# Attention kernel: one block of half-width products per head pair, and softmax denominators from four 32-column parts of TensorE's array

## The chip, the cores and the metric

The kernel runs on one core of one Trainium2 chip. The metric is the device time of the whole program in microseconds (us). Five engines work side by side, each through its own queue in order: TensorE (PE, matrix products into PSUM), VectorE (DVE), ScalarE (ACT), GpSimd (POOL) and SyncE (SP, which only issues DMAs here). They wait for each other on semaphores.

## The reference, cut to what is computed

```python
xn = _layernorm(x)                                    # x: 16 sequences x 512 tokens x 256, float32
# attention on xn, 16 heads of 64
h   = layernorm(xn) * ln_scale + ln_bias
c_q = h @ w_down_q.T ; c_kv = h @ w_down_kv.T         # 256 -> 128
q, k, v = c_q @ w_up_q.T, c_kv @ w_up_k.T, c_kv @ w_up_v.T     # 128 -> 16 x 64
q, k = rope(q), rope(k)
attn = softmax(q @ k.T / 8)                           # per head, 512 x 512
attention = (attn @ v) @ w_out.T + xn
# mixture of 8 experts on xn: each expert takes its 1024 best tokens still free
norm = layer_norm(xn) * ln_g + ln_b
expert lists = balanced_assignment(norm @ centroids.T)
ffn = routed + gelu(layer_norm(routed) @ w1[e] + b1[e]) @ w2[e] + b2[e]
out = x + attention + ffn
```

Only float32 results count; the top-k inside the attention of the original is not returned.

## The kernel before

The program has three stages: a layer norm stage that also computes the expert scores, the attention stage (197 to about 3040 us of the profiled span), and the expert stage. Only the attention stage is changed.

**Tiling.** The stage takes the 16 sequences one after the other, in a loop over 8 couples of sequences (`each_pair`, the last couple is written out). A sequence has 8 pairs of heads (`PAIRS`, index `p`; `g` counts pairs over all sequences). The 512 keys are 4 tiles of 128 (`TQ`, index `kt`). In split precision each projection is three products (`mm3`, L431 to L433, a high and a low part of each operand).

**A pair on TensorE.** `maxima` (L491, four groups j = 0..3, two query tiles of one head each) computes scores of the next pair with queries on partitions; VectorE takes their row maxima (`reduce`, L859) from the one buffer `mb`. `maxima_rows` (L496) transposes those maxima. `scores` (L508, L509) computes key tile `kt` against all queries, both heads, with the maxima folded in; ScalarE turns it into `probs` (`exps`, L675). `times_v` (L519) multiplies by V: each head is a product with 64 output columns, and head 0 and head 1 go to partitions 0 to 63 and 64 to 127 of `po`. `denominators` (L529) multiplies the same `probs` by 64 columns of ones into `xb`, so that every row of a half holds the sums of its head. `project` (L431 to L433) makes qA, qB, kA, kB (queries and keys and their rotation partners) of pair p + 2, also in `xb`. `out_pair` (L544) is the output projection.

**A pair on the others.** VectorE multiplies the projections by cos and sin (`rotate`, L867), GpSimd adds them (`sum_q` L986, `sum_k` L993), ScalarE rounds them to the high part (`rounded`, L658 to L662, and `rounded_k`, L667), VectorE and GpSimd subtract for the low part (`k_rest` L850, VectorE's `q_rest` L855, GpSimd's `q_rest` L979). VectorE also transposes the denominators in 32x32 blocks (`den_rows`, L881), takes reciprocals (L885), transposes them back (L887), and normalises the output (L894). The tile `xb` is used in the fixed order of `x_order`; a use may start when `x_read` says that the one before was read.

**Routing beside it.** While attention runs, the expert lists are found by a search: VectorE counts, and GpSimd adds the counts over partitions (`sum_partitions`, L1000, a library function), once in each of the first 13 of every 16 pairs. There is none in the last two sequences. So a couple of sequences has an even one with routing in all 8 pairs, and an odd one with routing in pairs 0 to 4.

**Order.** The order on each engine is written out by hand in its `body`. TensorE runs `times_v` and `denominators` of the pair before, scattered over the current pair: tiles 0 and 1, then scores, then the denominators, then tile 2, then tile 3. After pair 7 it does `out_pair` 0 to 5, then the last pair's products, then `out_pair` 6 and 7.

## Time and profile before

| | us |
|---|---|
| median of 3 runs | 3528.72 (3524.98 to 3530.72) |
| the profiled execution's own time | 3519.53 |
| its span, first to last instruction | 3517.5 |
| TensorE busy (products) | 3150.4, 90% |
| VectorE busy | 2330.2, 66% |
| ScalarE busy | 1471.8, 42% |
| GpSimd busy, as recorded | 977.2, 28% |
| mean granted TensorE clock | 0.968 of full speed |

The profiler records each instruction with start and length. An engine's idle time is put down to what ended it ("<-ACT at_kA L662": the ScalarE instruction of line 662); "issue" means that the profile shows nothing it waited for. "128*64" behind an operation is rows by columns of the array, "128x512" the shape it works on.

### The profile page before, as it was taken

The page shows a single profiled execution, that of the slowest core. Times are in us where ns is not written, and L with a number is a line of the kernel's source. Part 1 is how long each engine was busy: PE and PEld are TensorE (multiplying, and loading weights), DVE is VectorE, ACT ScalarE, POOL GpSimd, SP SyncE. Part 2 cuts the span into 40 slices and gives each one's busy share as a digit, 9 for nine tenths or more (in the row PEclk, how much of TensorE's full clock was granted, in tenths as well). Part 3 has the DMA queues.
Part 4 walks back from the last instruction along what each step waited for, and adds up shares of the span by engine and source line. Part 5 has one row for each costly group of instructions (what it writes and reads, how often), then busy time and mean ns, then how long its engine had stood idle before and what let it go on. Part 6 is the DMA issues. An engine that isn't in the chain of part 4 may idle for free. (4 is left out here: it accounts for less than half of the span.)

```text
span 3517.5 us, 42077 instructions
## 1 busy us (share of the span) xinstructions
PE 3150.4 (90%) x13308; PEld 1782.4 (51%) x13308; DVE 2330.2 (66%) x3435; ACT 1471.8 (42%) x1959; POOL 977.2 (28%) x780
## 2 busy tenths in 40 slices
PE   4589998999999989999999899999999999698888
PEld 1244544454545444545454545454545454387777
DVE  4468585858575858585858576858585747366655
ACT  3444453535344535453535353535344444132222
POOL 2222221212131212221312131312221434354543
PEclk8689999999999999999999999999999999899999
DMA  6300000000000000000000000000000000323231
GB/s 221 131 1 7 13 7 13 7 13 7 13 7 13 7 13 7 13 7 13 7 13 7 13 7 13 7 13 7 13 7 12 7 13 1 93 81 104 79 105 37
DMA packets 77835, 100.94 MB, mean 29 GB/s; under 512 B 16688, under 2 KB 60592, under 8 KB 77360
## 3 DMA queue, kind: packets, MB, share of 16 engines
q1 hardware_dynamic: 67248, 72.97, 6.3%
q0 software_dynamic: 10368, 25.21, 2.2%
q8 instruction: 117, 1.92, 0.2%
q14 instruction: 102, 0.84, 0.1%
HBM read 64.57 MB, written 33.59 MB: 28 GB/s over the span
## 5 line engine op out<-in xcount | busy, mean ns | idle before, releaser
L675 ACT ACTIVATE at_probs<-at_ring 128x1024 f32<-128x1024 f32 x512 | 523.8, 1023 | 725.8 <-PE at_ring L509 722.7
L859 DVE TENSOR_REDUCE at_mx<-at_maxima 128x2 f32<-128x1024 f32 x512 | 621.0, 1213 | 47.0 <-PE at_maxima L491 34.2
L519 PE MATMUL at_out<-at_probs,at_V 128*64 128x512 f32 x2048 | 520.6, 610 | 11.3 <-DVE at_oT L894 11.3
L491 PE MATMUL at_maxima<-at_kA,at_qC 128*128 128x512 f32 x1024 | 379.6, 452 | 103.9 <-DVE at_kA L850 61.2
L529 PE MATMUL at_mixed<-at_probs,ones 128*64 128x512 f32 x2048 | 466.9, 598 | 0.0
L850 DVE TENSOR_TENSOR at_kA<-at_kr,at_kA 64x512 fp32r<-64x512 f32 x256 | 206.5, 806 | 335.4 <-ACT at_kA L662 325.2
L508 PE MATMUL at_ring<-at_qC,at_kA 128*128 128x512 f32 x1024 | 421.9, 412 | 1.4 <-ACT at_V L685 0.3
L986 POOL TENSOR_TENSOR at_qr<-at_rot 128x512 f32<-128x512 f32 x128 | 162.6, 1271 | 922.0 <-issue 604.4
L509 PE MATMUL at_ring<-at_qD,at_kB 72*128 72x512 f32 x1024 | 407.9, 398 | 0.0
L491 PEld LDWEIGHTS at_maxima<-at_kA,at_qC 128*128 128x128 f32 x1024 | 157.2, 191 | 453.6 <-DVE at_mx L859 226.5
L979 POOL TENSOR_TENSOR at_qD<-at_qr,at_qC 64x512 fp32r<-64x512 f32 x128 | 210.3, 1643 | 511.8 <-ACT at_kA L662 511.6
L881 DVE STREAM_TRANSPOSE at_den_t<-at_mixed 128x512 f32<-128x512 f32 x128 | 91.8, 717 | 386.1 <-PE at_mixed L529 384.0
L658 ACT CAST at_qC<-at_qr 64x512 fp32r<-64x512 f32 x256 | 158.0, 617 | 341.1 <-POOL at_qr L986 334.9
L529 PEld LDWEIGHTS at_mixed<-at_probs,ones 128*64 128x64 f32 x2048 | 137.1, 136 | 269.1 <-issue 269.1
L508 PEld LDWEIGHTS at_ring<-at_qC,at_kA 128*128 128x128 f32 x1024 | 194.8, 190 | 146.0 <-DVE at_qD L873 64.2
L544 PE MATMUL at_maxima<-at_wo,at_oT 128*128 128x256 f32 x1024 | 240.1, 394 | 30.2 <-DVE at_qD L873 30.2
L1240 PE MATMUL ff_ps_o<-ff_w,ff_hh 128*128 128x256 f32 x1536 | 210.5, 288 | 43.4 <-DVE ff_hh L1318 43.4
L685 ACT COPY at_V<-at_ring 128x1024 f32<-128x1024 f32 x64 | 64.9, 1015 | 430.6 <-PE at_ring L433 430.6
L544 PEld LDWEIGHTS at_maxima<-at_wo,at_oT 128*128 128x128 f32 x1024 | 196.6, 196 | 79.3 <-DVE at_qD L873 35.4
L1240 PEld LDWEIGHTS ff_ps_o<-ff_w,ff_hh 128*128 128x128 f32 x1536 | 201.9, 192 | 59.3 <-DVE ff_hh L1318 51.4
L519 PEld LDWEIGHTS at_out<-at_probs,at_V 128*64 128x64 f32 x2048 | 115.7, 135 | 222.1 <-issue 178.3
L509 PEld LDWEIGHTS at_ring<-at_qD,at_kB 72*128 72x128 f32 x1024 | 195.4, 191 | 39.4
(162 smaller groups left out, 4829.1 us busy)
## 6 DMA issues: line engine op xcount, KB each, us to landing
rows_scratch<-ln_zb SPq DMA_DIRECT2D x16, 1024.0 KB, 8.5
at_zr<-rows_scratch SPq DMA_DIRECT2D x32, 512.0 KB, 3.4
ff_raw<-in_w SPq DMA_DIRECT2D x16, 1024.0 KB, 8.2
ln_x<-in_x SPq DMA_DIRECT2D x16, 512.0 KB, 3.9
rows_scratch<-at_zr SPq DMA_DIRECT2D x16, 512.0 KB, 3.0
raw_wq<-in_wq SPq DMA_DIRECT2D x1, 1024.0 KB
raw_wk<-in_wk SPq DMA_DIRECT2D x1, 1024.0 KB
at_wo<-in_woT SPq DMA_DIRECT2D x1, 1024.0 KB
```

Of the source, the lines that this page charges most:

```text
L491: last = T.matmul(mb[:, i], qC[:, par, head, q * P:(q + 1) * P], kA[:, par, head], start=True, stop=True)
L508: T.matmul(slot[:, head], kA[:, par, head, keys], qC[:, par, head], start=True, stop=False)
L509: last = T.matmul(slot[:, head], kB[0:DH + MROWS, par, head, keys], qD[0:DH + MROWS, par, head], start=False, stop=True)
L519: last = T.matmul(po[head * DH:(head + 1) * DH], V[:, kt, h * DH:(h + 1) * DH], probs[:, p % 2, kt, head], start=(kt == 0), stop=(kt == TQ ...
L529: last = T.matmul(xb[head * DH:(head + 1) * DH], t["ones"][:, 0:DH], probs[:, p % 2, kt, head], start=(kt == 0), stop=(kt == TQ - 1))
L544: last = T.matmul(mb[:, q // 2, (q % 2) * D:(q % 2 + 1) * D], oT[:, p, q * P:(q + 1) * P], wo[:, p], start=(p == 0 and q % 2 == 0), stop=( ...
L675: A.activation(probs[:, p % 2, kt], ring[ring_local(b, "S", p, kt) % 2][:], ACT.Exp, scale=SCALE).then_inc(ring_read, 1)
L850: V_.tensor_tensor(kA[o, par, head], kr[s], kA[s, par, head].bitcast(F32), ALU.subtract).then_inc(alo_ready, 1)
L859: V_.tensor_reduce(mx[:, 2 * j:2 * j + 2], mb[:], AX.X, ALU.max, negate=True).then_inc(m_read, 1)
L979: G.tensor_tensor(qD[0:DH, p % 2, 0], qr[0:DH], qC[0:DH, p % 2, 0].bitcast(F32), ALU.subtract).then_inc(qlo_ready, 1)
L986: G.tensor_tensor(qr[:], rot[:, 0], rot[:, 1], ALU.add).then_inc(qr_ready, 1)
L1240: last = T.matmul(acc(q), xx, ww, start=(f == 0 and m == 0 and q % 2 == 0), stop=(f == NF - 1 and m == 2), skip_group_check=True)
```

## The change

A pair's products with V and ones now stand together at the end of the same pair's turn, as one block: `times_v` tiles 0 to 2, `denominators`, `times_v` tile 3. So TensorE changes between full width and narrower parts once per pair instead of four times. `denominators` uses four parts of 32 columns: part q = 2 head + j takes key tiles j and j + 2 of its head, so even and odd tiles are summed apart. After VectorE's transpose a new product `den_halves` with a constant 0/1 matrix `halves` (16 columns of `den_t`) adds the two parts of each head and spreads the sum; VectorE takes the reciprocals straight from its PSUM result. It is a new use "sum" of `xb`, between "den" and qA of the next pair. ScalarE rounds all of the next pair before the first exponential, VectorE does both `k_rest` and `q_rest` ahead of the denominators, and its `normalise` moves up to behind the second row maximum. All eight `out_pair` now follow in a row, with the last `den_halves` before the fourth.

```diff
             for p in range(PAIRS):
-                order += [("den", p - 1)] if p else []
+                order += [("sum", p - 1)] if p else []
                 order += [(w, p + 2) for w in ("qA", "qB", "kA", "kB")] if p + 2 < PAIRS or kind != "odd_last" else []
                 order += [("list", j) for j in range(2) if LIST_AT.get((kind, j)) == p]
-            return order + [("den", PAIRS - 1)]
+                order += [("den", p)]
+            return order + [("sum", PAIRS - 1)]
...
-                for kt in range(TQ):
+                for half in range(TQ // 2):
                     for head in range(2):
-                        last = T.matmul(xb[head * DH:(head + 1) * DH], t["ones"][:, 0:DH], probs[:, p % 2, kt, head],
-                                        start=(kt == 0), stop=(kt == TQ - 1))
+                        for j in range(2):
+                            q = 2 * head + j
+                            last = T.matmul(xb[32 * q:32 * q + 32], t["ones"][:, 0:32], probs[:, p % 2, 2 * half + j, head],
+                                            start=(half == 0), stop=(half == TQ // 2 - 1))
                 last.then_inc(x_full, 1)
+
+            def den_halves(xs, p):
+
+                pe.wait_ge(x_read, x_at(xs, ("den", p)) + 1)
+                T.matmul(xb[:, 0:S // 32], t["halves"][:], den_t[:, ::32], start=True, stop=True).then_inc(x_full, 1)
...
+                    for kt in range(TQ - 1):
+                        times_v(b, g, p, kt)
+                    denominators(b, xs, p)
+                    times_v(b, g, p, TQ - 1)
...
-                for p in range(PAIRS - 2):
-                    out_pair(b, p)
-                for kt in range(TQ - 1):
-                    times_v(b, g, PAIRS - 1, kt)
-                denominators(b, xs, PAIRS - 1)
-                times_v(b, g, PAIRS - 1, TQ - 1)
-                for p in (PAIRS - 2, PAIRS - 1):
+                for p in range(PAIRS):
+                    if p == 3:
+                        den_halves(xs, PAIRS - 1)
                     out_pair(b, p)
...
                     if nxt:
                         rounded(g + 1, p + 1, 0, done)
+                        rounded(g + 1, p + 1, 1, None)
+                        rounded_k(p + 1)
                     exps(b, g, p, 0)
-                    if nxt:
-                        rounded(g + 1, p + 1, 1, None)
                     exps(b, g, p, 1)
-                    if nxt:
-                        rounded_k(p + 1)
...
-                dve.wait_ge(x_read, x_at(xs, ("den", p)) + 1)
-                V_.reciprocal(rec_col[:], den_t[:, ::32]).then_inc(rec_step, 1)
-                dve.wait_ge(rec_step, 2 * g + 1)
+                dve.wait_ge(x_full, x_at(xs, ("sum", p)) + 1)
+                V_.reciprocal(rec_col[:], xb[:, 0:S // 32]).then_inc(x_read, 1)
+                dve.wait_ge(x_read, x_at(xs, ("sum", p)) + 1)
                 V_.transpose(rec[:], rec_col[:].unsqueeze(2).broadcast_to([P, S // 32, 32])).then_inc(rec_step, 1)
...
+        "halves": ((p[:, None] // DH == p[None, :] // DH) & (p[:, None] % 32 == p[None, :] % 32)).astype(np.float32),
```

Where the block of narrow products stands on TensorE, from the transpose of one pair's maxima on. Before, with the first and last rows of the groups between (in the new file the same instructions stand one line further down):

```order
L496 MATMUL at_maxima<-ident,at_mx 8x128
L519 MATMUL at_out<-at_probs,at_V 64x512 x4
...
L508 MATMUL at_ring<-at_qC,at_kA 128x512
...
L529 MATMUL at_mixed<-at_probs,ones 64x512 x8
...
L491 MATMUL at_maxima<-at_kA,at_qC 128x512 x2
...
L431 MATMUL at_mixed<-at_cl,at_wq 128x512
...
L519 MATMUL at_out<-at_probs,at_V 64x512 x2
```

Now:

```order
L497 MATMUL at_maxima<-ident,at_mx 8x128
L520 MATMUL at_out<-at_probs,at_V 64x512 x4
...
L520 MATMUL at_out<-at_probs,at_V 64x512 x2
...
L532 MATMUL at_mixed<-at_probs,ones 32x512 x8
L520 MATMUL at_out<-at_probs,at_V 64x512 x2
...
L509 MATMUL at_ring<-at_qC,at_kA 128x512
...
L492 MATMUL at_maxima<-at_kA,at_qC 128x512 x2
L538 REGISTER_ALU
L539 MATMUL at_mixed<-at_den_t,halves 128x16
L470 REGISTER_ALU
L432 MATMUL at_mixed<-at_cl,at_wq 128x512
```

The products with V and ones stand ahead of the scores in one block, and the small product L539 stands between the first maxima and the first projection.

On VectorE, from the start of a pair's turn to its second projection, before:

```order
L850 TENSOR_TENSOR at_kA<-at_kr,at_kA 64x512
L878 REGISTER_ALU
L881 STREAM_TRANSPOSE at_den_t<-at_mixed 128x512
L858 ISA
L859 TENSOR_REDUCE at_mx<-at_maxima 128x2
L849 REGISTER_ALU
L850 TENSOR_TENSOR at_kA<-at_kr,at_kA 64x512
...
L867 TENSOR_TENSOR at_rot<-at_mixed,at_cos 128x512
L885 RECIPROCAL at_rec_col<-at_den_t 128x16
L886 ISA
L887 STREAM_TRANSPOSE at_rec<-at_rec_col 128x512
```

Now:

```order
L848 TENSOR_TENSOR at_kA<-at_kr,at_kA 64x512
L847 REGISTER_ALU
L848 TENSOR_TENSOR at_kA<-at_kr,at_kA 64x512
L853 TENSOR_TENSOR at_qD<-at_qr,at_qC 64x512
L876 REGISTER_ALU
L879 STREAM_TRANSPOSE at_den_t<-at_mixed 128x512
L856 ISA
L857 TENSOR_REDUCE at_mx<-at_maxima 128x2
L882 REGISTER_ALU
L883 RECIPROCAL at_rec_col<-at_mixed 128x16
L885 STREAM_TRANSPOSE at_rec<-at_rec_col 128x512
...
L865 TENSOR_TENSOR at_rot<-at_mixed,at_cos 128x512
```

Both subtractions for the keys and the one for the queries now stand ahead of the first transpose and the first row maximum, and the reciprocals ahead of the first rotation.

## Rows read from the trace of the kernel before

**Rows 1.** one window over the attention stage: length, busy time per engine, granted clock, DMA

```profile
197.00:3040.00 2843.00, 2655.41 (x10560) 1379.22 (x10559) 1963.19 (x2872) 1273.05 (x1667) 705.62 (x564) 0.99 0.03 9
```

**Rows 2.** timeline, GpSimd, two pairs with routing: start, length, operation, idle before it

```profile
417.82 1.78 POOL L979 TENSOR_TENSOR at_qD<-at_qr,at_qC 64x512 fp32r<-64x512 f32 x1 [0.75 <-ACT at_kA L662]
...
425.50 0.49 POOL L1000 PARTITION_ALL_REDUCE at_rt_tot<-at_rt_cnt  x1 [5.90 <-DVE at_qD L855]
...
433.18 1.26 POOL L986 TENSOR_TENSOR at_qr<-at_rot 128x512 f32<-128x512 f32 x1 [7.18 <-issue]
...
436.42 1.78 POOL L979 TENSOR_TENSOR at_qD<-at_qr,at_qC 64x512 fp32r<-64x512 f32 x1 [0.75 <-ACT at_kA L662]
```

**Rows 3.** one line, L1000: its two kinds of instructions, ns min/median/max, first and last start

```profile
L1000 POOLq MODIFY_POOL_CONFIG  x182: 1/4/12, 205.8 to 2603.1; - x182
L1000 POOL PARTITION_ALL_REDUCE at_rt_tot<-at_rt_cnt x91: 401/487/871, 211.7 to 2608.7; - x91
```

**Rows 4.** timeline, TensorE, last sequence, no routing: transposes L496, four pairs apart

```profile
2911.46 0.27 PE L496 MATMUL at_maxima<-ident,at_mx 128*8 128x128 f32 x1
...
2984.16 0.27 PE L496 MATMUL at_maxima<-ident,at_mx 128*8 128x128 f32 x1
```

**Rows 5.** groups by line: count, busy us, mean ns of one, idle before

```profile
L859 DVE TENSOR_REDUCE at_mx<-at_maxima 128x2 f32<-128x1024 f32 x512 | 621.0, 1213 | 47.0 <-PE at_maxima L491 34.2
...
L529 PE MATMUL at_mixed<-at_probs,ones 128*64 128x512 f32 x2048 | 466.9, 598 | 0.0
...
L867 DVE TENSOR_TENSOR at_rot<-at_mixed,at_cos 128x512 f32<-128x512 f32 x256 | 177.1, 692 | 29.8 <-PE at_mixed L433 21.7
```

**Rows 6.** timeline, TensorE: blocks of half-width products, and what follows one

```profile
410.42 1.94 PE L519 MATMUL at_out<-at_probs,at_V 128*64 128x512 f32 x8 [0.17 <-DVE at_oT L894]
...
425.56 1.08 PE L519 MATMUL at_out<-at_probs,at_V 128*64 128x512 f32 x4
...
426.57 0.72 PE L491 MATMUL at_maxima<-at_kA,at_qC 128*128 128x512 f32 x2
...
427.13 0.40 PE L508 MATMUL at_ring<-at_qC,at_kA 128*128 128x512 f32 x1
...
427.37 0.40 PE L509 MATMUL at_ring<-at_qD,at_kB 72*128 72x512 f32 x1
```

**Rows 7.** timeline, three engines: a pair's start, from the key cast to the reciprocals

```profile
417.13 0.62 ACT L662 CAST at_kA<-at_kr 64x512 fp32r<-64x512 f32 x1
...
417.78 0.69 DVE L850 TENSOR_TENSOR at_kA<-at_kr,at_kA 64x512 fp32r<-64x512 f32 x1 [3.40 <-ACT at_kA L662]
...
418.49 0.72 DVE L881 STREAM_TRANSPOSE at_den_t<-at_mixed 128x512 f32<-128x512 f32 x1
...
419.27 0.50 PE L431 MATMUL at_mixed<-at_cl,at_wq 128*128 128x512 f32 x1
...
419.29 1.23 DVE L859 TENSOR_REDUCE at_mx<-at_maxima 128x2 f32<-128x1024 f32 x1
...
422.20 0.71 DVE L887 STREAM_TRANSPOSE at_rec<-at_rec_col 128x512 f32<-128x512 f32 x1
```

**Rows 8.** timeline, GpSimd: first and last pair of one sequence, first of the next

```profile
561.56 1.79 POOL L979 TENSOR_TENSOR at_qD<-at_qr,at_qC 64x512 fp32r<-64x512 f32 x1 [32.39 <-ACT at_kA L662]
...
693.89 1.78 POOL L979 TENSOR_TENSOR at_qD<-at_qr,at_qC 64x512 fp32r<-64x512 f32 x1 [0.75 <-ACT at_kA L662]
...
739.24 1.78 POOL L979 TENSOR_TENSOR at_qD<-at_qr,at_qC 64x512 fp32r<-64x512 f32 x1 [27.83 <-ACT at_kA L662]
```

**Rows 9.** timeline, TensorE: last pair's transpose L496 and the end of a sequence

```profile
526.84 0.27 PE L496 MATMUL at_maxima<-ident,at_mx 128*8 128x128 f32 x1
...
529.13 10.63 PE L544 MATMUL at_maxima<-at_wo,at_oT 128*128 128x256 f32 x48 [2.01 <-DVE at_qD L873]
...
546.70 3.87 PE L544 MATMUL at_maxima<-at_wo,at_oT 128*128 128x256 f32 x16
```

**Rows 10.** timeline, TensorE: transpose L496 of the last pair of a routed sequence

```profile
705.20 0.27 PE L496 MATMUL at_maxima<-ident,at_mx 128*8 128x128 f32 x1
```

More of the change, by code:

```diff
@@ L554, in body @@
                     g = PAIRS * b + p
-                    prev = (b, g - 1, p - 1)
                     ahead = not last or p + 2 < PAIRS
@@ L565, in mxs @@
                             maxima(g + 1, p + 1, j, b)
-                    if p:
-                        times_v(*prev, 0)
-                        times_v(*prev, 1)
                     scores(b, g, p, 0)
                     scores(b, g, p, 1)
+                    mxs(0)
                     if p:
-                        denominators(b, xs, p - 1)
-                    mxs(0)
+                        den_halves(xs, p - 1)
                     proj("qA")
-                    if p:
-                        times_v(*prev, 2)
                     mxs(1)
+                    scores(b, g, p, 2)
                     proj("qB")
-                    scores(b, g, p, 2)
                     mxs(2)
+                    scores(b, g, p, 3)
                     proj("kA")
-                    if p:
-                        times_v(*prev, 3)
                     mxs(3)
-                    scores(b, g, p, 3)
                     proj("kB")
@@ L883, in reciprocals @@
             def reciprocals(xs, g, p):
-                dve.wait_ge(x_read, x_at(xs, ("den", p)) + 1)
-                V_.reciprocal(rec_col[:], den_t[:, ::32]).then_inc(rec_step, 1)
-                dve.wait_ge(rec_step, 2 * g + 1)
+                dve.wait_ge(x_full, x_at(xs, ("sum", p)) + 1)
+                V_.reciprocal(rec_col[:], xb[:, 0:S // 32]).then_inc(x_read, 1)
+                dve.wait_ge(x_read, x_at(xs, ("sum", p)) + 1)
                 V_.transpose(rec[:], rec_col[:].unsqueeze(2).broadcast_to([P, S // 32, 32])).then_inc(rec_step, 1)
             def normalise(b, last, g, p):
-                dve.wait_ge(rec_step, 2 * g + 2)
+                dve.wait_ge(rec_step, g + 1)
                 dve.wait_ge(pv_full, g + 1 + PV0)
@@ L914, in body @@
                         k_rest(g + 1, p + 1, 0)
+                        k_rest(g + 1, p + 1, 1)
+                        q_rest(g + 1, p + 1)
                     if p:
@@ L917, in body @@
                     red(0)
-                    if nxt:
-                        k_rest(g + 1, p + 1, 1)
-                    turn("qA")
                     if p:
                         reciprocals(xs, g - 1, p - 1)
+                    turn("qA")
                     red(1)
+                    if p:
+                        normalise(b, last, g - 1, p - 1)
                     turn("qB")
-                    if nxt:
-                        q_rest(g + 1, p + 1)
                     red(2)
@@ L929, in body @@
                     red(3)
-                    if p:
-                        normalise(b, last, g - 1, p - 1)
                     turn("kB")
@@ L1359, in build @@
             "ones": sb("ones", [P, P]),
+            "halves": sb("halves", [P, P]),
             "ffn_g": sb("ffn_g", [P, KD]),
@@ L1390, in _ @@
                     (t["ones"][:], a["ones"]),
+                    (t["halves"][:], a["halves"]),
                     (t["ffn_g"][:], a["ffn_g"]),
```

## Prediction, made before the changed kernel was run

> **What bounds the kernel now.** I first read one window over the attention stage: TensorE is busy for 2655 of 2843 us, 93%, at a granted clock of 0.99 [rows 1]. By that view alone every microsecond taken from TensorE is a microsecond won. So I then read GpSimd's own timeline, though the page calls it idle most of the time. Between two starts of its query subtraction (417.82 and 436.42) lie 18.60 us [rows 2]: the subtraction 1.78, then 5.90 before L1000, L1000 itself 0.49, then 7.18 before the query sum, two sums of 1.26 each, and 0.75 until ScalarE has cast the keys. That adds up to 18.6 with nothing left over. The two gaps are the point. The profile gives one to "issue" and one to VectorE's L855, but neither fits a wait: what the query sum needs (projection qB read) was there long before, and the counts for L1000 are made at the start of the pair's turn. They stand only around the 91 library calls, and each call is accompanied by two changes of GpSimd's configuration [rows 3]. I take them as GpSimd's own time for entering and leaving the library function, about 13.5 us a call. So in a pair with routing GpSimd is as full as TensorE. Of 128 pairs 91 are such.
>
> Without routing, in the last sequence, four pairs take 2984.16 - 2911.46 = 72.7 us, 18.18 each [rows 4]. There TensorE sets the pace. So two engines have nearly the same period, 18.5 (GpSimd, where there is routing) and 18.2 (TensorE, elsewhere), and the change shortens only the second.
>
> **TensorE's work in a pair, changed.** The denominators take 466.9 us in 128 pairs, 3.65 each [rows 5]. A block with one tile of V takes 1.08, one with two tiles 1.94, so a tile is 0.86 [rows 6]; a block of four tiles of ones follows the same rate. Two 64-column products thus run fully beside each other, since eight of them cost what four tiles cost. If four 32-column products do the same, denominators cost half, 1.83 at most and 1.72 by the 0.86. Lower bound 1.72, upper bound 3.65 (no more than two at a time). I take the lower one: the only row on packing shows no loss from one part to two.
>
> A change of width costs too: the one-tile block starts at 425.56 and the maxima behind it at 426.57, 0.15 more than its 0.86, and the two maxima products take 0.56 where two full-width products take 2 x 0.24 [rows 6]. With about 0.1 ahead of the block that is 0.3 a block. Four blocks become one: 0.9 less. This agrees with the Trainium skill, page "TensorEngine Tiling (Array Packing)", section "Key Properties", by which a change of the tiling mode drains the array; the new change between 64 and 32 columns inside the block is of that kind, too.
>
> The small product (128 rows, 16 columns) has its nearest row in the transpose L496, 0.27 us [rows 4]; a restarted full-width product, 0.50 [rows 7], is the upper end. It lies beside the first row maximum (1.21) and costs nothing as long as that covers it.
>
> TensorE's pair is then: scores 4 x 0.94, maxima 4 x 0.47, projections 4 x 0.70 (four, two and three products of 0.235 [rows 6]), transpose 0.15, V 3.4, denominators 1.72, width changes 0.3, small product 0.2: 14.2 us instead of about 17.
>
> **The new hand-overs.** In exchange there is a chain that did not exist. I walk a pair with K = the end of the key sum L993 (417.06 in [rows 7], by the cast at 417.13), with steps taken from these rows. Before: key cast ends K + 0.69, VectorE's first key subtraction K + 0.72 to 1.41, maxima from K + 1.46, denominators' transpose K + 1.43, first row maximum K + 2.2 [rows 7]. Now VectorE has the second key subtraction ahead of the transpose, and ScalarE's casts (0.62 each, three more) give it at K + 2.6; so: subtractions until 3.95, transpose until 4.69, first maximum 4.69 to 5.90, reciprocal to 6.16 (the small product runs from 4.75), and only then projection qA on TensorE, since it overwrites `xb`: 6.22 to 7.18, beside the transpose back (0.71 [rows 7]). TensorE stands still for 2.5 us before the small product and 1.0 after it. Then maxima, rotations and row maxima alternate as before, with a row maximum of 1.21, a rotation of 0.69 [rows 5], and each waiting for the other engine: row maxima end at 9.1, 11.7 and 13.8, the transpose L496 stands at 13.9, last rotation at 14.5, V and denominators from 14.0 to 19.3, the next pair's two scores to 21.2, its maxima to 21.9.
>
> With routing the next K comes at 18.5. The last rotation (14.5) is needed by the key sum at 17.2: 2.7 to spare. The next first row maximum can start at 18.5 + 4.69 = 23.2, and TensorE's maxima are done at 21.9: 1.3 to spare. So GpSimd keeps its 18.5 and **the gain in these pairs is nothing**; TensorE's saved 3 us turns into idle time. Without routing the period is from one first row maximum (4.69) to the next possible one (21.9 + 0.05): 17.3 instead of 18.18, 0.9 less. Bounds: the wait before qA grows with each hand-over I under-cost; at the upper end it eats the 0.9.
>
> **The end of a sequence.** Before, from L496 of pair 7 to the output projection 529.13 - 526.84 = 2.3 us pass in a wait for VectorE; the last V and denominators take 546.70 - 529.13 - 10.63 = 6.9 [rows 9]. Now the wait is covered by the block: 0.1 + 2.6 + 1.7 + 0.9 + 0.1 + 0.2 = 5.5 in place of 9.2, so 3.7 less. But where pair 7 has routing, its L496 stands 705.20 - 693.89 = 11.3 after GpSimd's subtraction [rows 8, 10], and by my walk now at 13.9 - 0.7 = 13.2; that gives back 1.9. What comes after (V projections until the next subtraction at 739.24 [rows 8]) is unchanged. Seven cycles inside that sequence take 693.89 - 561.56 = 132.3 and stay: 18.9 each, as two of them hold a further GpSimd subtraction.
>
> **The sum.** Seven sequences with routing throughout: 7 x (3.7 - 1.9) = 13. Seven with none in pairs 5 to 7: two intervals and the end, 7 x (2 x 0.9 + 3.7) = 38. The last two sequences without routing: 7 intervals and an end each, 2 x (6.3 + 3.7) = 20, of which I take 18, since the last pairs have no projections. Together 69 us. From the profiled execution's 3519.5 that leaves 3450; the median of the runs before is 9 us above it, so 3529 - 69 = **3460**.
>
> **Rivals.**
> 1. *GpSimd's gaps are waits and not its own work.* For it: the profile names VectorE for some. Against: every cycle closes at 0.75 us, and the gaps hardly vary. Then 84 cycles inside sequences fall by up to 1.2 as well, 100 less, and the 13 comes back: about 3350. Chance 0.07.
> 2. *The four parts pack less than fourfold*: half-way between the two ends, 2.7 us. Then 27 intervals without routing and 16 ends lose 1.0 each, 43 us: 3503. The traces so far show only two parts, without loss. The Trainium skill, page "TensorE: Matmul & The Clock Gate", section "Part 3: Packing small matmuls", gives 2.38 times for three column parts and 3.07 times for four row parts; by the latter the block would take an estimated 3.65 x 2 / 3.07 = 2.4 us, and the time would be some 3489. Chance 0.12.
> 3. *No more than two parts run at a time: slower.* Denominators stay at 3.65. TensorE's maxima end at 23.8 instead of 21.9, past the 23.2 that VectorE could meet, so the period is 19.1 with routing, too. Then 63 routed cycles (those without the further subtraction as cover) lose 0.6 each, 38 us, and 27 others 0.9, 24 us; the ends still win 16 x 1.9 - 13 = 17. 3529 + 45 = 3574. It decides as soon as the block costs over 1.3 us more than walked. Chance 0.10.
> 4. *The hand-overs are longer than walked*, 0.15 us at each of six: the period without routing stays at 18.2 and only the ends gain, 16 x 3.7 - 13 = 46 less: 3483, and up to 3510 if routed pairs pass their slack. Chance 0.16.
> 5. *The granted clock falls*, since TensorE is idle for 4 of 18.5 us in a routed pair. Its 14.2 us of work take up to 28 at the lower of the two levels (1.2 instead of 2.4 GHz), 10 us over the period for each pair hit. The stage's 0.99 [rows 1] holds with idle stretches of 2 us at every sequence's end. Time above 3550. Chance 0.03.
>
> **How the numbers follow.** The walk as it stands has 0.52: 3460, and 3440 to 3480 by its roundings. With rivals 2 and 4 the range goes up to 3505, and I let it reach down to 3420 for a partial rival 1; what is outside (rival 3, the clock, the rest of rival 1, the tail of rival 4) is about 0.2. A difference of 0.2%, 7 us, is about what a measurement of this kernel can tell from no change. Faster by more: 0.84. Within: 0.04, from rival 4 at its long end. Slower by more: 0.12, rival 3 and the clock with little left over.
>
> **What would show it.** Right: GpSimd's cycle in a routed pair still 18.5, with the same two gaps and 0.75 at its end; TensorE's busy share in the stage near 80% instead of 93%; eight 32-column products in about 1.9 us; last-sequence pairs 17.3 apart; L496 some 13.2 us after GpSimd's subtraction in routed pairs. Wrong: shorter gaps around L1000 (rival 1); the denominators near 2.4 to 2.7 (2) or 3.65 (3); pairs of 18 us without routing although the block is short (4); a granted clock well under 0.99 (5).

## The result: slower by 3.7%, with TensorE less busy

The changed kernel takes 3658.04 us (median of 4 runs, 3653.32 to 3662.22). The kernel before, in the same series, takes 3529.12 us (median of 4). The ratio is 1.0367, 95% interval 1.0349 to 1.0385: 129 us slower, where 69 us less was predicted. The profiled execution has a span of 3660.3 us (before 3517.5).

The page of the changed kernel: span, TensorE's busy time, its busy share and granted clock in 40 slices, and three groups of instructions with their idle time before them:

```profile
span 3660.3 us, 42688 instructions
...
PE 3066.3 (84%) x13564; PEld 1909.3 (52%) x13564; DVE 2296.1 (63%) x3435; ACT 1457.4 (40%) x1959; POOL 980.6 (27%) x780
...
PE   4578888888888888889888988888888998788988
...
PEclk8689998989988999989898989898999999899999
...
L982 POOL TENSOR_TENSOR at_qr<-at_rot 128x512 f32<-128x512 f32 x128 | 163.2, 1275 | 1157.3 <-issue 875.3
...
L532 PE MATMUL at_mixed<-at_probs,ones 128*32 128x512 f32 x2048 | 246.2, 598 | 0.0
...
L432 PE MATMUL at_mixed<-at_cl,at_wq 128*128 128x512 f32 x256 | 147.6, 576 | 113.1 <-DVE at_rec_col L883 102.7
```

One window over the attention stage (length, busy time per engine, granted clock, DMA):

```profile
197.00:3170.00 2973.00, 2562.17 (x10766) 1500.13 (x10766) 1927.57 (x2868) 1257.98 (x1667) 709.84 (x564) 0.92 0.03 9
```

TensorE does its work in 93 us less than in [rows 1], and the denominators take 246.2 us instead of 466.9 [rows 5]. Still the stage is some 130 us longer: TensorE stands still for 411 us of it instead of 188. The granted clock fell from 0.99 to 0.92 of full speed. The group that grew is GpSimd's query sum L982, ahead of which GpSimd now sits idle for 1157.3 us, 875.3 of them put down to "issue". The same sum stood at L986 before, with 922.0 us of idle time ahead of it:

```profile
L986 POOL TENSOR_TENSOR at_qr<-at_rot 128x512 f32<-128x512 f32 x128 | 162.6, 1271 | 922.0 <-issue 604.4 <-DVE at_qD L855 269.3 <-DVE at_rt_work L783 38.7
```

Where the time lies can be added up, in the two profiled executions, from the 128 transposes of the row maxima (L496 before, L497 now), from each one's start to the next one's:

| from one transpose to the next | count | before, us | now, us | difference, us |
|---|---|---|---|---|
| inside a sequence, with a library call on GpSimd or the way out of one | 84 | 1602 (19.07 each) | 1804 (21.48) | +202 |
| inside a sequence, without one | 27 | 517 (19.14) | 497 (18.41) | -20 |
| across the start of a sequence's first pair, 16 steps | 16 | 689 (43.1) | 655 (40.9) | -34 |
| last transpose to the end | 1 | 516 | 512 | -4 |

The differences add up to 144 us, as the two profiled spans lie 143 apart; the medians lie 129 apart, since the profiled execution before was one of the shorter ones. Three rows are near what was predicted. The first, with a prediction of "nothing", holds the whole loss and more. GpSimd's own rows give a loss of that size: from the end of the library call to the start of the query sum 7.07 us passed on average before (6.67 to 8.05), and now 9.62 (7.52 to 11.41). That is 2.55 us in each of 91 calls, 232 us in all.

### The profile page after: what moved, and what is told of

It is laid out like the page before. It is cut to its first block and busy times, and to the rows that moved or that the text cites. A ratio compares the mean times of both kernels' runs of the same rounds, so it can differ in the third digit from the quotient of the medians.

```text
span 3660.3 us, 42688 instructions
## 1 busy us (share of the span) xinstructions
PE 3066.3 (84%) x13564; PEld 1909.3 (52%) x13564; DVE 2296.1 (63%) x3435; ACT 1457.4 (40%) x1959; POOL 980.6 (27%) x780
## 3 DMA queue, kind: packets, MB, share of 16 engines
q8 instruction: 117, 1.92, 0.2%
## 5 line engine op out<-in xcount | busy, mean ns | idle before, releaser
L520 PE MATMUL at_out<-at_probs,at_V 128*64 128x512 f32 x2048 | 497.3, 606 | 0.0
L982 POOL TENSOR_TENSOR at_qr<-at_rot 128x512 f32<-128x512 f32 x128 | 163.2, 1275 | 1157.3 <-issue 875.3
L509 PE MATMUL at_ring<-at_qC,at_kA 128*128 128x512 f32 x1024 | 464.1, 453 | 0.5 <-ACT at_V L685 0.4
L492 PE MATMUL at_maxima<-at_kA,at_qC 128*128 128x512 f32 x1024 | 396.2, 473 | 75.1 <-DVE at_kA L848 39.0
L510 PE MATMUL at_ring<-at_qD,at_kB 72*128 72x512 f32 x1024 | 446.9, 436 | 0.0
L492 PEld LDWEIGHTS at_maxima<-at_kA,at_qC 128*128 128x128 f32 x1024 | 213.1, 226 | 191.9 <-DVE at_mx L857 73.6
L509 PEld LDWEIGHTS at_ring<-at_qC,at_kA 128*128 128x128 f32 x1024 | 224.9, 220 | 154.0 <-issue 96.6
L865 DVE TENSOR_TENSOR at_rot<-at_mixed,at_cos 128x512 f32<-128x512 f32 x256 | 177.0, 691 | 147.3 <-PE at_mixed L434 145.1
L510 PEld LDWEIGHTS at_ring<-at_qD,at_kB 72*128 72x128 f32 x1024 | 221.2, 216 | 49.0
L532 PE MATMUL at_mixed<-at_probs,ones 128*32 128x512 f32 x2048 | 246.2, 598 | 0.0
L432 PE MATMUL at_mixed<-at_cl,at_wq 128*128 128x512 f32 x256 | 147.6, 576 | 113.1 <-DVE at_rec_col L883 102.7
L865 DVE TENSOR_TENSOR at_rot<-at_mixed,at_sin 128x512 f32<-128x512 f32 x256 | 176.3, 689 | 98.5 <-PE at_mixed L434 97.8
```

The costliest lines, as they stand in the source:

```text
L492: last = T.matmul(mb[:, i], qC[:, par, head, q * P:(q + 1) * P], kA[:, par, head], start=True, stop=True)
L509: T.matmul(slot[:, head], kA[:, par, head, keys], qC[:, par, head], start=True, stop=False)
L510: last = T.matmul(slot[:, head], kB[0:DH + MROWS, par, head, keys], qD[0:DH + MROWS, par, head], start=False, stop=True)
L520: last = T.matmul(po[head * DH:(head + 1) * DH], V[:, kt, h * DH:(h + 1) * DH], probs[:, p % 2, kt, head], start=(kt == 0), stop=(kt == TQ ...
L532: last = T.matmul(xb[32 * q:32 * q + 32], t["ones"][:, 0:32], probs[:, p % 2, 2 * half + j, head], start=(half == 0), stop=(half == TQ // ...
L865: V_.tensor_tensor(rot[:, (0 if q else 2) + (what[1] == "B")], xb[:], (sin if what[1] == "B" else cos)[:], ALU.mult).then_inc(x_read, 1)
```

## What GpSimd waits for

Timeline of the changed kernel over one pair with routing, three engines; columns as in [rows 2]. K, the end of the key sum, is 220.84 + 1.26 = 222.10:

```profile
220.84 1.26 POOL L989 TENSOR_TENSOR at_kr<-at_rot 128x512 f32<-128x512 f32 x1
...
222.86 1.29 POOL L975 TENSOR_TENSOR at_qD<-at_qr,at_qC 64x512 fp32r<-64x512 f32 x1 [0.75 <-ACT at_kA L662]
...
226.57 1.18 DVE L857 TENSOR_REDUCE at_mx<-at_maxima 128x2 f32<-128x1024 f32 x1
...
226.70 0.61 PE L539 MATMUL at_mixed<-at_den_t,halves 128*128 128x16 f32 x2 [1.22 <-DVE at_den_t L879]
...
227.98 0.80 PE L432 MATMUL at_mixed<-at_cl,at_wq 128*128 128x512 f32 x1 [0.66 <-DVE at_rec_col L883]
...
229.95 0.49 POOL L996 PARTITION_ALL_REDUCE at_rt_tot<-at_rt_cnt  x1 [5.80 <-issue]
...
231.66 0.68 DVE L892 TENSOR_TENSOR at_oT<-at_out,at_rec 128x512 f32<-128x512 f32 x1
...
231.98 0.63 PE L432 MATMUL at_mixed<-at_cl,at_wq 128*128 128x512 f32 x1
...
232.41 0.63 PE L433 MATMUL at_mixed<-at_cl,at_wq 128*128 128x512 f32 x1
...
233.43 0.69 DVE L865 TENSOR_TENSOR at_rot<-at_mixed,at_sin 128x512 f32<-128x512 f32 x1 [1.09 <-PE at_mixed L434]
...
241.35 1.26 POOL L982 TENSOR_TENSOR at_qr<-at_rot 128x512 f32<-128x512 f32 x1 [10.91 <-issue]
...
244.60 1.78 POOL L975 TENSOR_TENSOR at_qD<-at_qr,at_qC 64x512 fp32r<-64x512 f32 x1 [0.75 <-ACT at_kA L662]
```

The library call ends at 230.44. The query sum L982 reads projections qA and qB after VectorE has rotated them, and the rotation of qB (the one with `at_sin`) ends at 234.12, 3.7 us later. If the 7.2 us were merely time that GpSimd needs after a call, counted from the call's end, the sum could start at 237.6. It starts at 241.35, 7.23 us behind the rotation and 10.91 behind the call. All 91 calls show this: the rotation of qB ends behind the call, and the sum starts 7.38 us after the rotation (6.84 to 7.96). Before, the same rotation had ended on average 1.2 us ahead of the call's end. In the pair of [rows 2] it did so at 424.62, with the call over at 425.99. One row of the kernel before, VectorE:

```profile
423.94 0.68 DVE L867 TENSOR_TENSOR at_rot<-at_mixed,at_sin 128x512 f32<-128x512 f32 x1
```

So the long gap after a call isn't GpSimd's own time counted from the call's end. It begins when the next ordinary instruction has got what it waits for. The profile shows what begins there: the change of GpSimd's configuration, as its row stands under the query sum's line. Changed kernel, lines L982 and L996 (ns min/median/max, first and last start):

```profile
L982 POOLq MODIFY_POOL_CONFIG  x182: 11/11/11, 212.8 to 2774.7; - x182
...
L996 POOL PARTITION_ALL_REDUCE at_rt_tot<-at_rt_cnt x91: 401/487/490, 210.9 to 2771.6; - x91
```

The last call takes 0.40 us and ends at 2772.0, and the configuration is changed at 2774.7, 2.7 us later. For the same pair of instructions before:

```profile
L986 POOLq MODIFY_POOL_CONFIG  x182: 11/83/83, 212.0 to 2609.8; - x182
```

The last call started at 2608.7 [rows 3], ended at 2609.1, and the change stood 0.6 us behind it, an exception (the longest was 0.69). Over all 91, the change stood 0.02 us behind the call on average before, and 2.45 us now. From the change to the sum it was 7.04 us before and 7.16 now. Two numbers add up serially which the prediction took for one: a wait for qB, and a fixed time of 7.0 to 7.2 us to leave the library function, which starts only when that wait is over.

Why qB comes later is in the same timeline. VectorE has two key subtractions and one for the queries ahead of the first transpose. TensorE's first projection waits for the small product's reciprocal (0.66 here, 102.7 us over 110 pairs). And the products from 227.98 on start 0.43 us apart instead of 0.24 [rows 6], since the granted clock fell there. Windows of the same pair (length, TensorE, weight loads, VectorE, ScalarE, GpSimd, granted clock):

```profile
227.00:230.00 3.00, 2.34 (x7) 1.84 (x7) 1.88 (x4) 0.77 (x1) 0.05 (x1) 0.50 0.00 0
230.00:233.00 3.00, 3.00 (x9) 2.32 (x8) 2.26 (x3) 0.78 (x1) 0.44 (x1) 0.50 0.00 0
...
236.00:242.00 6.00, 5.61 (x33) 1.76 (x32) 5.13 (x11) 0.00 (x0) 0.65 (x1) 1.00 0.00 0
```

For six microseconds TensorE runs at the lower of its two levels (1.2 GHz), behind a stretch with stops (0.50 before L492 at 224.75, 1.22 before L539, 0.66 before L432). In the trace's clock record, time at that level within the attention stage is 61 us before (197 to 3040) and 498 us now (197 to 3170).

Two causes were thus to be told apart: the exit's place behind the wait for qB (theory X), and the fallen clock by itself (theory Y). The expectations below go by these two letters.

## Experiments

### A write of GpSimd's own behind each call, as a memset

```diff
+        leave = sb("rt_leave", [P, 1])
...
                 G.partition_all_reduce(tot[:, 0:width], cnt[:, 0:width], P, RADD).then_inc(rt_total, 1)
+                G.memset(leave[:], 0.0)
```

In the changed kernel:

> The changed kernel, with one tiny fill of a scratch column by GpSimd right behind each library call, ahead of the waits of the query sum. Theory X (leaving the library takes 7.0 us and starts only when the next ordinary GpSimd instruction has passed its wait, which is the wait for projection qB): leaving now starts at once, GpSimd's cycle in a routed pair falls from about 21 to about 18.6 us, and the time to 3455 to 3490. Theory Y (the time was lost to TensorE's granted clock, 0.91 instead of 0.97): the wait of GpSimd is only a symptom, the clock stays near 0.91 and the time near 3650.

In the kernel before:

> The kernel before with the same tiny fill. X: in the kernel before the wait for qB was over when the library call ended, in about nine of ten pairs, so nothing is won: 3520 to 3535. It also bounds what the fill itself costs. Y: 3529, too. A clear gain here would mean that the library call is left sooner for another reason.

Measured: 3649.87 us, 1.0377 (1.0359 to 1.0394), and 3516.92 us, 0.9998 (0.9985 to 1.0012). The first expectation missed by theory X, and the time is the one named for theory Y. But the timeline shows that what was to be tested did not take place (GpSimd, changed kernel with the memset):

```profile
230.05 0.49 POOL L997 PARTITION_ALL_REDUCE at_rt_tot<-at_rt_cnt  x1 [5.85 <-issue]
230.42 0.16 POOL L998 MEMSET at_rt_leave<- 128x1 f32 x1
241.39 1.26 POOL L983 TENSOR_TENSOR at_qr<-at_rot 128x512 f32<-128x512 f32 x1 [10.81 <-issue]
```

The memset runs at once, in the library's configuration, and sets no exit off; the configuration change stays with the query sum, 2.46 us behind the call. So this run decides nothing between the theories; it shows that a memset does not bring the exit about.

### The same with a tiny tensor_tensor

```diff
                 G.partition_all_reduce(tot[:, 0:width], cnt[:, 0:width], P, RADD).then_inc(rt_total, 1)
+                G.tensor_tensor(leave[:], t["ident"][:, 0:1], t["ident"][:, 0:1], ALU.mult)
```

In the changed kernel:

> The changed kernel, with a one-column product of GpSimd (the same kind of instruction as the sums) behind each library call. The fill tried before did not bring GpSimd out of the library's configuration: the configuration change still stood at the query sum, 2.46 us behind the call on average. Theory X: this one does, so the 7.0 us begin at the end of the call; GpSimd's cycle in a routed pair is 18.6 to 19, the time 3440 to 3490. Theory Y (clock): over 3600.

In the kernel before:

> The kernel before with the one-column product behind each library call (the fill of the earlier run did not change the configuration, so that run was no control). X: in this kernel the configuration change followed the call by 0.02 us on average, nothing is to be won: 3515 to 3535, the same as before.

Measured: 3485.12 us, ratio to before 0.9891 (0.9871 to 0.991), and 3522.66 us, 1.0012 (0.9996 to 1.0028). One column of 128 partitions, which nobody reads, takes some 170 us from the changed kernel and nothing from the kernel before. The configuration change has moved to the new instruction (line L998, then GpSimd's timeline):

```profile
L998 POOLq MODIFY_POOL_CONFIG  x182: 82/83/83, 212.1 to 2588.4; - x182
```

```profile
249.46 0.49 POOL L997 PARTITION_ALL_REDUCE at_rt_tot<-at_rt_cnt  x1 [5.97 <-issue]
256.83 0.18 POOL L998 TENSOR_TENSOR at_rt_leave<-ident 128x1 f32<-128x1 f32 x1 [6.88 <-DVE at_rot L866]
256.99 1.26 POOL L983 TENSOR_TENSOR at_qr<-at_rot 128x512 f32<-128x512 f32 x1
```

The exit now lies beside the wait for qB: 6.88 us idle and the sum right behind. The profile puts the idle time down to VectorE's rotation, though this instruction reads nothing of it: the time is the exit's. This shows theory X. It decides against theory Y as the main cause too: the loss is gone though the granted clock of the stage is still 0.94, nearer to the changed kernel's 0.92 than to the 0.99 of before.

### qB earlier, by VectorE's order alone

In the changed kernel the second key subtraction goes behind the reciprocals, and the query subtraction behind the rotation of qB, as before:

```diff
                     if nxt:
                         k_rest(g + 1, p + 1, 0)
-                        k_rest(g + 1, p + 1, 1)
-                        q_rest(g + 1, p + 1)
...
                         reciprocals(xs, g - 1, p - 1)
+                    if nxt:
+                        k_rest(g + 1, p + 1, 1)
                     turn("qA")
...
                     turn("qB")
+                    if nxt:
+                        q_rest(g + 1, p + 1)
```

> The changed kernel, with VectorE's second key subtraction and its query subtraction back behind the reciprocals, as far as the kernel before had them. The first row maximum then waits for one subtraction less: about 2.5 us earlier after the key sum, so qB is rotated near 8 us after it, before the library call ends (8.9). X: GpSimd's cycle 18.5 to 18.8, time 3455 to 3500. Y: idle time of TensorE in a routed pair is the same in sum, the clock stays low, over 3600.

Together with the tiny tensor_tensor:

> VectorE's subtractions behind the reciprocals, and the one-column product behind each library call. X: only 0.28 us on average were left between the end of the call and the configuration change, 25 us over 91 calls; at most these come back: 3450 to 3475, if the product itself costs nothing. Y: as without it, 3476.

Measured: 3475.68 us, 0.9881 (0.986 to 0.9903), and 3486.74 us, 0.9892 (0.987 to 0.9914). The configuration change stands 0.28 us behind the call in the first. GpSimd's timeline, one call and the sum behind it:

```profile
251.14 0.49 POOL L998 PARTITION_ALL_REDUCE at_rt_tot<-at_rt_cnt  x1 [5.81 <-issue]
258.60 1.27 POOL L984 TENSOR_TENSOR at_qr<-at_rot 128x512 f32<-128x512 f32 x1 [6.98 <-issue]
```

This is theory X from the other side: nothing is added to GpSimd, only qB is ready in time again, and the loss is gone. It isn't free: pairs without routing take 18.3 us instead of 17.1. There two subtractions (0.69 each) now stand between VectorE's row maxima, and TensorE's later maxima wait for those (0.17 and 0.68 us in the pair from 2869.44). The second kernel was expected lower (3450 to 3475) and gains nothing over the first: the 0.28 us of wait are gone, but from the configuration change to the sum it now takes 7.33 us instead of 7.06, the tiny instruction included.

### TensorE kept busy where it stops

The first group of maxima is computed four times in every pair, so that TensorE stops less and the clock holds:

```diff
-                for i in range(2):
+                for i in [0, 1] * (4 if j == 0 else 1):
```

> The changed kernel, with the first group of maxima products of each pair computed four times instead of once (same result), which fills most of the 2 us in which TensorE waits for the denominators' transpose, and delays nothing, since VectorE comes to them later. Y: the granted clock goes back to 0.97 and the time below 3530. X: the way from the key sum to the rotated qB is long also at full clock (about 10.5 us against 8.9 until the library call ends), so only the part of the wait that comes from slow stretches goes: GpSimd's cycle near 20.2, time 3570 to 3600, with a clock near 0.97.

The same in pairs with routing alone, on top of the tiny tensor_tensor:

> The changed kernel with the one-column product of GpSimd behind each library call, and the first group of maxima products computed four times in the routed pairs only. X and Y together (the wait behind the library call is the main loss, slow stretches of TensorE a second one): without the fill 328 us of the attention stage were at the lower clock and routed pairs varied between 17.2 and 22 us; with it the clock is 0.96 or more, and the time 3440 to 3475. X alone, the clock being of no account once the wait is gone: 3485, as without the fill.

Measured: 3607.93 us, 1.0261 (1.0236 to 1.0286), and 3470.44 us, 0.9853 (0.9819 to 0.9887). Windows over the stage, first kernel, second kernel, and the one with the tensor_tensor alone for comparison (the changed kernel as it was has 0.91 in this window):

```profile
200.00:3040.00 2840.00, 2555.16 (x11213) 1507.49 (x11211) 1872.22 (x2818) 1230.47 (x1629) 680.68 (x534) 0.97 0.03 9
```

```profile
200.00:3040.00 2840.00, 2546.89 (x11386) 1504.98 (x11385) 2010.62 (x2888) 1267.91 (x1679) 725.10 (x674) 0.97 0.04 12
```

```profile
200.00:3040.00 2840.00, 2507.16 (x10892) 1463.58 (x10891) 2038.26 (x2886) 1264.10 (x1676) 724.88 (x673) 0.94 0.04 12
```

With useless work added the changed kernel is 91 us behind the kernel before instead of 129, a gain of 38, less than expected (3570 to 3600). By theory Y alone it would have gone below 3530. The clock is at 0.97, and the wait for qB falls from 2.45 to 1.72 us. So theory Y holds for a part: about 0.7 us of the 2.45, through the products ahead of qB. Where the exit no longer waits for qB, the same filling moves the ratio from 0.9891 to 0.9853 with overlapping intervals, which is not decided. What the low clock is shown to cost, it costs on the path to qB.

### Each half of the change alone

The new order with the old two-part denominators, without the small product:

```diff
-            def den_halves(xs, p):
...
-                    if p:
-                        den_halves(xs, p - 1)
...
-                V_.reciprocal(rec_col[:], xb[:, 0:S // 32]).then_inc(x_read, 1)
+                V_.reciprocal(rec_col[:], den_t[:, ::32]).then_inc(rec_step, 1)
```

> The changed order alone: the block at the pair's end with the denominators of two 64-column parts as before, and no small product, so projection qA waits for the transpose only and not for the first maximum and the reciprocal. X: the way to the rotated qB is 1.5 us shorter than in the changed kernel, which leaves about 0.9 us of wait behind each library call, 82 us; the denominators are 1.8 us longer, so unrouted pairs take 17.5 to 18.2: 3540 to 3590. Y: TensorE is busier by 1.8 us a pair, the clock is near 0.95, 3560 to 3600.

The order of before with the four-part denominators and the small product, and the reciprocals right behind the first row maximum:

```diff
                     mxs(0)
+                    if p:
+                        den_halves(xs, p - 1)
                     proj("qA")
...
                     red(0)
+                    if p:
+                        reciprocals(xs, g - 1, p - 1)
                     if nxt:
                         k_rest(g + 1, p + 1, 1)
                     turn("qA")
-                    if p:
-                        reciprocals(xs, g - 1, p - 1)
```

> The four-part denominators and the small product alone, in the order of the kernel before; VectorE takes the reciprocals right behind the first maximum. X: qA starts some 1.5 us later after the key sum than before, where 1.3 us were spare, so the wait behind the library call is 0.2 to 0.6 us, 20 to 50 us in sum; the block is 1.8 us shorter, of which unrouted pairs and the 16 ends keep a part: 3500 to 3540. Y: TensorE is less busy, the clock falls to about 0.94: over 3540.

Measured: 3560.95 us, 1.0106 (1.0083 to 1.0128), and 3623.01 us, 1.0277 (1.0256 to 1.0299). The second missed its 3500 to 3540 by far. Their times alone decide nothing, as the first lies in the range of either theory and the second in that of theory Y ("over 3540"). But both have the same trace of the same cause. GpSimd's query sum, the new order first, then the denominators alone (idle before it, us and times):

```profile
L970 POOLq MODIFY_POOL_CONFIG  x182: 11/11/11, 213.7 to 2656.1; - x182
...
  issue: 741.6, 91
```

```profile
L996 POOLq MODIFY_POOL_CONFIG  x182: 11/11/83, 211.7 to 2734.6; - x182
...
  issue: 724.4, 89
```

In each the configuration change stands 1.1 us behind the call's end, so each half delays qB by itself. By their edits the new order does it by VectorE's subtractions, and the small product by the hand-over ahead of qA; that was not tested apart. For the second kernel the wait isn't the whole account either: its granted clock is 0.93 in the stage, and its steps with routing lost more than the wait gives (the count below).

### Without the library call

In the changed kernel the sum over partitions is made by TensorE: a product of ones with the counts, into free columns of the small product's use of `xb`, and a copy by VectorE.

```diff
+            def counts(e, k):
+                pe.wait_ge(rt_count, SUMS * e + k + 1)
+                width = CANDS if 1 <= k <= ROUNDS else 1
+                return T.matmul(xb[:, 16:16 + width], t["ones"][:], cnt[:, 0:width], start=True, stop=True)
...
+                return V_.tensor_copy(tot[:, 0:width], xb[:, 16:16 + width])
...
-                    if not last_two and PAIRS * odd + p < SUMS:
-                        sum_partitions(i, PAIRS * odd + p)
```

> The changed kernel without the library calls: TensorE adds the counts over partitions by a product with ones, in the same use of its tile as the small product, and VectorE copies them out. X: with entry (5.9 us), call and exit (7.0) gone from GpSimd, routed pairs keep the pace that unrouted pairs of the changed kernel have, 17.2 us instead of about 21: 91 of them give some 300 us, time 3340 to 3400. Y: the time was lost to the clock, and nothing of that changes: over 3550.

The same in the kernel before, where the product needs a use of `xb` of its own:

> The kernel before, with the library call's sum over partitions made on TensorE instead (one product of ones with the counts behind the first maxima of a pair, copied by VectorE ahead of the first row maximum); nothing of the change in it. If the library call's cycle on GpSimd (18.5 us) holds the kernel before only by the little that it lies above TensorE's 18.2, taking the call away brings little there: the pairs with routing go to 18.2 to 18.4, 84 times 0.2 to 0.7 us less, so 3460 to 3505 against some 3520, and the greater part of what the changed kernel with the same sums won (3373) is the change's own, 90 to 130 us, which GpSimd's cycle hid. Rival: the library calls cost the kernel before much more than their cycle shows (by the time that VectorE waits for their result), and most of that gain comes without the change: 3380 to 3430.

Measured: 3372.57 us, 0.9584 (0.9559 to 0.961), and 3583.55 us, 1.0172 (1.0151 to 1.0194). The first beats both kernels, by 146 us and by some 285. The second is slower than before, where both readings in its expectation had a gain. TensorE in the first (a pair's small products and the projection behind them):

```profile
602.00 0.29 PE L539 MATMUL at_mixed<-at_den_t,halves 128*128 128x16 f32 x2
602.14 0.37 PE L547 MATMUL at_mixed<-at_rt_cnt,ones 128*128 128x7 f32 x2
603.71 0.50 PE L432 MATMUL at_mixed<-at_cl,at_wq 128*128 128x512 f32 x1 [1.21 <-DVE at_rec_col L902]
```

and TensorE in the second, from one pair's transpose to the next:

```profile
417.98 0.27 PE L497 MATMUL at_maxima<-ident,at_mx 128*8 128x128 f32 x1
...
425.92 0.73 PE L492 MATMUL at_maxima<-at_kA,at_qC 128*128 128x512 f32 x2
...
426.89 0.38 PE L538 MATMUL at_mixed<-at_rt_cnt,ones 128*128 128x7 f32 x2 [0.23 <-DVE at_den_t L890]
...
427.53 0.51 PE L432 MATMUL at_mixed<-at_cl,at_wq 128*128 128x512 f32 x1 [0.26 <-DVE at_rt_tot L896]
...
437.14 0.27 PE L497 MATMUL at_maxima<-ident,at_mx 128*8 128x128 f32 x1
```

In the changed kernel the count product stands 0.14 us behind the other one, in a place where TensorE must wait anyway, and most pairs with routing take 17.3 us, nearly as those without it (17.1). In the kernel before it brings a hand-over of its own, with two waits of 0.23 and 0.26, and TensorE has no slack to hide it: 19.16 us from transpose to transpose, where the kernel before has pairs of 18.2. So without GpSimd's calls the kernel before wins nothing that could pay for 1 us of TensorE; TensorE bounded many of its routed pairs already. Between the two kernels with the same sums lie 211 us. By an estimate (91 pairs, 19.2 us each against the 18.2 of pairs without routing) some 91 of them are this hand-over, which another place for the product might spare (that was not tried). The rest, some 120, would be the change's own.

### One count for all of them

If theory X is right, each kernel's time is a constant plus 91 times what its gap after the call exceeds the 7.07 us of before:

| kernel | to before, us | gap after the call, us | 91 x excess, us | what is left, us | the 84 steps with routing, us to before |
|---|---|---|---|---|---|
| changed | +129 | 9.62 | 232 | -103 | +202 |
| with memset | +133 | 9.52 | 223 | -90 | +192 |
| maxima four times | +91 | 8.75 | 153 | -62 | +146 |
| new order alone | +35 | 8.15 | 98 | -63 | +62 |
| VectorE's order back | -41 | 7.34 | 25 | -66 | +17 |
| with tensor_tensor | -41 | 7.29 | 20 | -61 | +17 |
| both of these | -39 | 7.28 | 19 | -58 | +36 |
| tensor_tensor, maxima four times | -48 | 7.14 | 7 | -55 | +11 |
| four-part denominators alone | +97 | 8.19 | 102 | -5 | +143 |
| before with tensor_tensor | +4 | 7.16 | 8 | -4 | -8 |

The last column is measured in the profiled executions, like the first row of the table of steps above, and is the direct test: 84 of the 91 gaps lie in these steps. It follows 84/91 of the excess within 20 us, but for two kernels. The new order alone pays less (62 us for 90), and the four-part denominators alone pay more (143 for 94). Why is open.

What is left is not one constant. The two kernels of the old order have next to nothing, those with the new order 55 to 66 us to their credit, and 90 to 103 where the gap is longest. The 55 to 66 look like the 69 of the prediction, but that is partly luck: the new order alone has them without the four-part denominators, and with VectorE's order back they come from the steps across sequences (65 us less than before) and not from the pairs without routing (5 us more). So the gap's length sorts the results from -48 to +133; it does not confirm the terms of the sum.

## Why the prediction was wrong, step by step

- **The denominators: near.** A pair's block takes 246.2 / 128 = 1.92 us, against 1.72 predicted and bounds of 1.72 to 3.65. Four parts are 1.9 times as fast as two (3.65 / 1.92); rivals 2 and 3 are out. What was taken as showing it beforehand, that eight products of ones cost what four tiles of V cost, could not: both are products in two parts. The 1.92 shows it. The Trainium skill, page "TensorE: Matmul & The Clock Gate", section "Part 3: Packing small matmuls", gives 3.07 times for four row parts, by which the block was estimated at 2.4 us. These are column parts, and the trace has 1.92.
- **Pairs without routing: right.** In the last sequence (changed kernel, TensorE, four pairs apart):

```profile
3063.98 0.27 PE L497 MATMUL at_maxima<-ident,at_mx 128*8 128x128 f32 x1 [0.26 <-DVE at_mx L857]
...
3132.53 0.27 PE L497 MATMUL at_maxima<-ident,at_mx 128*8 128x128 f32 x1 [0.26 <-DVE at_mx L857]
```

  That is 68.55 / 4 = 17.14 us each, where 17.3 was forecast. Rival 4 (longer hand-overs) is out.
- **The ends of sequences: near.** 2.2 us less at each of 16 steps and 4 at the end, 38 in all, where the sum had some 46 for the 16 ends.
- **"The last rotation (14.5) is needed by the key sum at 17.2: 2.7 to spare. ... So GpSimd keeps its 18.5": the step that failed.** It looked at the key sum, the last thing that GpSimd needs from VectorE, and passed over the query sum, the first. By the walk's own numbers the second row maximum ends at K + 9.1. With `normalise` (0.68) and the rotation of qB (0.69) behind it, qB is ready at K + 10.5. The library call ends at K + 8.9 by [rows 2] (425.99 - 417.06). So qB is 1.6 us late already at full clock, and 1.6 x 91 = 146 us would have turned 3460 into some 3600. Measured were 2.45 us of wait, and 1.72 with the clock at 0.97: the greater part is the order's, and about 0.7 the clock's.
- **"I take them as GpSimd's own time": half right.** Both gaps are fixed times, 5.9 and 7.0 to 7.2 us. But the second starts only when the sum's waits are over. In the kernel before qB was there in time in nearly every pair, so its trace couldn't tell the two readings apart. The row of 7.18 had two readings, the prediction weighed only "own time" against "wait", and not "own time that starts behind the wait".
- **Rival 5, the clock: too low at 0.03.** The clock fell, to 0.92 in the stage. Its mechanism was foreseen, but its price was read against TensorE's own period (14.2 us of work that "take up to 28"). What it is seen to cost is 0.7 us on the path to qB, in the kernel with maxima four times. Its time, "above 3550", is where the result lies, but by luck: most of the loss has the other cause.
- Among the rivals none had GpSimd's cycle grow. That cycle was called "as full as TensorE", so whatever delays what it waits for was the first thing to price.

## What to carry to other kernels

When an engine's cycle closes with nothing left over, each gap in it needs two questions: how long is it, and behind which wait does it begin. A fixed cost that starts only when a wait is over turns every delay of that input into a longer cycle, even where "needed by" seems late enough. It can be moved off by an instruction that needs nothing and forces it early, or by work that avoids it. And useful time saved on the busiest engine comes back as stops, so check which path its clock then slows.

## What the runs showed of the hardware

- Leaving the library function on GpSimd took 7.0 to 7.3 us on average. A tensor_tensor set it off once its waits were over (2.45 us behind the call where it waited for qB, at once where it waited for nothing); a memset of 0.16 us behind the call did not.
- Entering took 5.9 us at each of the 91 calls (535.6 us before them all). The Trainium skill, page "GPSIMD Engine Reference", section "2.1 Instruction dispatch", gives 5.95 us for the first call of a freshly loaded kernel. The trace agrees on the size, and here it is paid at each call; ordinary work lies between any two of them.
- Four 32-column parts ran nearly twice as fast as two of 64: the same products of ones take 3.65 us as two parts [rows 5] and 1.92 as four.
- In the pair shown, the granted clock was 0.50 for six microseconds behind stops of 0.50, 1.22 and 0.66 us. Such stretches add up to 498 us of the attention stage, against 61 before. They cost about 0.7 us a pair where they lay on the path to a wait that counted; where they didn't, the kernel with fewer of them was 7 us better against the kernel before (48 us faster instead of 41), which is not clear of noise.
